# The sum over four heads of expert weights: on GpSimd, or in the PSUM accumulation of PE's transposes

## The edit

The three additions of heads on GpSimd are taken out. PE transposes each block of each head and accumulates the four transposes of a block in PSUM, 32 transposes a tile. The sum of the 64 extra columns now goes over all four heads at once on VectorE, and is added to column 1,023 of head 0 rather than copied over it.

```diff
-            def sum_pairs(s, q, pairs):
-                for h in pairs:
-                    pool.wait_ge(b["act"], HEADS * s + h + 2)
-                    pool.tensor_tensor(picked[:, q, h], picked[:, q, h], picked[:, q, h + 1], ALU.add)\
-                        .then_inc(b["sum1"], 1)
-
-            def sum_rest(s, q):
-                pool.wait_ge(b["sum1"], 2 * s + 2)
-                pool.tensor_tensor(picked[:, q, 0], picked[:, q, 0], picked[:, q, 2], ALU.add)\
-                    .then_inc(b["sum2"], 1)
-
             def step_b(t, q, live):
-                if 3 in live:
-                    sum_pairs(t - 3, 1 - q, (0,))
                 if 0 in live:
                     ln_rstd(pool, q, t, b["ve"], b["rstd"])
-                if 3 in live:
-                    sum_pairs(t - 3, 1 - q, (2,))
-                    sum_rest(t - 3, 1 - q)
                 if 1 in live:
                     grids(t - 1, 1 - q)
...
                 if B2:
-                    dve.wait_ge(b["sum2"], s + 1)
-                    dve.tensor_reduce(tail[:, r:r + 1], picked[:, r, 0, HID - 1:GRID], AX.X, ALU.add)\
+                    dve.wait_ge(b["act"], HEADS * s + HEADS)
+                    dve.tensor_reduce(tail[:, r:r + 1], picked[:, r, :, HID:GRID], AX.XY, ALU.add)\
                        .then_inc(b["tail"], 1)
                 if B1:
                     weigh(p, q, 1)
                 if B2:
                     dve.wait_ge(b["tail"], s + 1)
-                    dve.tensor_copy(picked[:, r, 0, HID - 1:HID], tail[:, r:r + 1]).then_inc(b["last"], 1)
+                    dve.tensor_tensor(picked[:, r, 0, HID - 1:HID], picked[:, r, 0, HID - 1:HID], tail[:, r:r + 1], ALU.add)\
+                       .then_inc(b["last"], 1)
...
                         for m in range(4):
-                            last = pe.transpose((banks[7] if g else banks[0])[:, m * P:(m + 1) * P],
-                                                picked[:, r, 0, (4 * g + m) * P:(4 * g + m + 1) * P], ident[:, :])
+                            for h in range(HEADS):
+                                last = pe.matmul((banks[7] if g else banks[0])[:, m * P:(m + 1) * P],
+                                                 picked[:, r, h, (4 * g + m) * P:(4 * g + m + 1) * P], ident[:, :],
+                                                 is_transpose=True, start=(h == 0), stop=(h == HEADS - 1))
                         last.then_inc(b["st"], 1)
```

More of the change, by code:

```diff
@@ L323, in build @@
         b = sems("b", "ve rstd xn xT xTs sim simS mx cand ext t8 nm d8 e8 z rz grid dots "
-                      "pick pickx ex zz act sum1 sum2 tail last st sts up act2 y x")
+                      "pick pickx ex zz act tail last st sts up act2 y x")
         c = sems("c", "ones ve rstd xn ab xT xTs kv vb kex k1 kvm kvms qT qex q1 den deni "
@@ L988, in step_c @@
                     if isinstance(t, int) and t <= 2:
-                        act.wait_ge(b["sum1"], 2 * T)
+                        act.wait_ge(b["st"], 2 * T)
                     act.wait_ge(c["kv"], s + 1)
```

## What the kernel has to compute

```python
sim = jnp.einsum('pbthn,hkpn->pbthk', q, keys)
scores_xy, idx_xy = jax.lax.top_k(sim, K)                 # K = 8, per head
...
scores, pk = jax.lax.top_k(all_scores, K)                 # the best 8 of 8 x 8 pairs
indices = jnp.take_along_axis(all_idx, pk, axis=-1)
de = down_embed[indices]
ue = up_embed[indices]
w = jax.nn.silu(jnp.einsum('btd,bthkd->bthk', hidden_states, de) * jax.nn.softmax(scores, axis=-1))
experts_states = jnp.einsum('bthk,bthkd->btd', w, ue)     # sums over heads h and picks k
dense = jnp.einsum('bti,di->btd', jax.nn.silu(jnp.einsum('btd,id->bti', hidden_states, W_up)), W_down)
return dense + experts_states
```

## The kernel as it stood

| | before |
|---|---|
| device time, median of 3 runs | 799.61 us (798.88 to 800.79) |
| span of the profiled execution | 796.8 us |
| PE busy | 666.5 us (84%) |
| VectorE (DVE) busy | 599.3 us (75%) |
| GpSimd (POOL) busy | 472.1 us (59%) |
| ScalarE (ACT) busy | 388.6 us (49%) |
| the sums in `sum_pairs` (L440), 32 | 81.4 us, 2546 ns each |
| the grids (L431), 64 | 153.9 us, 2434 ns each |
| the transposes of `picked` (L1153), 128 | 28.2 us busy, 56.6 us idle before them |

### Profiler output for the unedited kernel

How to read it: one execution, slowest core, us unless ns; L and a number is a source line. 1 busy time by engine, 2 the same in 40 slices (tenths; PEclk the granted TensorE clock), 3 DMA queues, 4 the chain that set the end, 5 groups by cost and what they waited for, 6 DMA issues and landing times.

```text
span 796.8 us, 13109 instructions
## 1 busy us (share of the span) xinstructions
PE 666.5 (84%) x3588; PEld 546.7 (69%) x3589; DVE 599.3 (75%) x1435; ACT 388.6 (49%) x750; POOL 472.1 (59%) x428
## 2 busy tenths in 40 slices
PE   6898397988777887777886799999835999999994
PEld 5785174676555676555675678888625899999993
DVE  3786999999999999999999358899854455545540
ACT  3442575765666765666766445555510333223321
POOL 2114678766787666787677416777621555566551
PEclk9999789988889988889989799999955999999998
DMA  6522000000000000000000065656020111111120
GB/s 235 198 76 67 0 1 0 1 1 1 0 0 0 0 0 0 0 0 0 0 1 0 1 232 185 197 171 225 22 69 13 38 52 54 55 52 47 46 48 8
DMA packets 19729, 41.73 MB, mean 52 GB/s; under 512 B 4014, under 2 KB 12207, under 8 KB 19057
## 3 DMA queue, kind: packets, MB, share of 16 engines
q1 hardware_dynamic: 14400, 26.24, 10.2%
q0 software_dynamic: 3312, 8.13, 3.7%
q10 hardware_dynamic: 1984, 6.98, 2.5%
HBM read 37.14 MB, written 5.11 MB: 53 GB/s over the span
## 4 chain that ended last, share of the span: by engine, by line
PE 49%; DVE 28%; issue 13%; DMA 5%; POOL 2%; ACT 1%; DVEq 1%; SPq 0%; POOLq 0%; ACTq 0%
PE bank L1294 8%; DVE region L592 7%; DVE region L584 7%; PE bank L1160 6%; PE bank L1104 5%; PE table_dots L1280 4%; DMA region<-tokens,index_in 4%; DVE xn L347 3%; PE bank L1280 3%; PE bank L1153 3%; PE bank L1212 2%; PE bank L1043 2%; PE bank L1214 2%; DVE region L586 2%; PE bank L1194 2%
## 5 line engine op out<-in xcount | busy, mean ns | idle before, releaser
L431 POOL TENSOR_TENSOR region<-region 128x1024 f32<-128x1024 f32 x64 | 153.9, 2434 | 10.0 <-ACT region L928 10.0
L592 DVE TENSOR_TENSOR region<-region 128x1088 f32<-128x1088 f32 x64 | 156.8, 2452 | 0.0
L352 POOL TENSOR_TENSOR rstd<-ve,neg_half 128x1 f32<-128x1 f32 x71 | 39.3, 554 | 166.8 <-DVE ve L343 166.8
L901 ACT ACTIVATE region<-region,rz 128x1088 f32<-128x1088 f32 x64 | 75.2, 1201 | 64.4 <-DVE region L592 64.4
L440 POOL TENSOR_TENSOR region<-region 128x1088 f32<-128x1088 f32 x32 | 81.4, 2546 | 30.9 <-ACT region L901 30.9
L1294 PE MATMUL bank<-region 128*128 x368 | 83.4, 380 | 0.8 <-DVE region L822 0.8
L1104 PE MATMUL bank<-region 128*128 128x256 f32 x256 | 82.0, 479 | 0.8 <-DVE xs L600 0.8
L584 DVE SCALAR_TENSOR_TENSOR region<-region,table_dots 128x1024 f32<-128x1024 f32 x64 | 81.3, 1271 | 1.0 <-issue 0.8
L1153 PE MATMUL bank<-ident,region 128*128 128x128 f32 x128 | 28.2, 393 | 56.6 <-DVE region L630 56.6
L1294 PEld LDWEIGHTS bank<-region 128*128 128x128 f32 x368 | 68.1, 190 | 9.5 <-issue 1.2
L1104 PEld LDWEIGHTS bank<-region 128*128 128x128 f32 x256 | 61.9, 250 | 18.0 <-issue 6.7
(11 more groups left out here) (197 smaller groups left out, 1476.0 us busy)
## 6 DMA issues: line engine op xcount, KB each, us to landing
region<-in_w SPq DMA_DIRECT2D x32, 512.0 KB, 4.8
ctxb<-in_ctxT SPq DMA_DIRECT2D x32, 128.0 KB, 2.1
xs<-in_x SPq DMA_DIRECT2D x16, 128.0 KB, 2.3
tokens<-xs SPq DMA_DIRECT2D x16, 128.0 KB, 4.4
region<-in_demb ACTq DMA_DIRECT2D x1, 1024.0 KB, 4.9
region<-in_wup ACTq DMA_DIRECT2D x1, 1024.0 KB, 4.7
region<-in_wdn ACTq DMA_DIRECT2D x1, 1024.0 KB, 5.5
region<-in_uemb ACTq DMA_DIRECT2D x1, 1024.0 KB, 4.8
```

The costliest lines, as they stand in the source:

```text
L431: pool.tensor_tensor(grid[:, r, h, 0:HID].rearrange("p (a b) -> p a b", b=NK), simS[:, r, h * NK:h * NK + NX].unsqueeze(2).to_broadcast([P ...
L592: dve.tensor_tensor(picked[:, r, h], picked[:, r, h], grid[:, r, h], ALU.mult).then_inc(b["zz"], 1)
L901: act.activation(picked[:, q, h], picked[:, q, h], ACT.Silu, scale=rz[:, q, h:h + 1])\
```

## Expected

The prediction took a PE and VectorE loop of about 24 us a tile as the bound: 2.8 - 0.5 = 2.3 us times about 15 tiles, 34 us, less 5 at the end; 799.6 + 29 = 829 us, range 814 to 840.

## On the chip

New time over old: 1.0571, so slower.

The changed kernel took 845.05 us (median of 4 runs, 843.66 to 845.48), the kernel before beside it 800.2 us: a ratio of 1.0571, 95% interval 1.054 to 1.0602. It is slower by 45 us. The profiled execution has a span of 843.2 us.

A forecast was written before the change was run, and what follows sets the result against it.

The forecast's parts named there:

- the loop that sets the period: Feed-forward stage, about 24 us a tile: VectorE's weights, PE's transposes, second dense half and experts' product, then VectorE's result add.
- the last VectorE work before PE's transposes would come 0.5 us earlier in each tile: VectorE before the transposes: earlier grids bring it forward up to 0.8 us, the longer tail sum takes back some 0.3.
- PE's part of the loop: PE, each tile: 32 transposes cost 4.5 us more, the dense half at full clock 1.7 less; 2.8 us longer.
- The end of the stage: Last tile, which nothing overlaps: no longer waits for two GpSimd sums of 2.5 us, 5 us back.
- The sum: Feed-forward loop: 2.8 - 0.5 = 2.3 us a tile, times about 15 tiles, 34 us.
- The way to the other side: PE's clock stays full or rises sooner, its part stays as long; about 793 us. Chance of faster 0.09.
- The direction: Whole kernel: slower 0.88, the same 0.03, faster 0.09.

## Review

### Why the prediction was wrong

The kernel became 45 us slower, 3.4 us in each tile of mid-stage, because the change added to the loop that sets the period: PE's part of it, from its first transpose to VectorE's add of the result, became 2.4 us longer (8.91 to 11.29) by 24 more transposes, and a new addition of one element on VectorE, for which PE waits, took 1.7 us more than the copy that it replaced. Earlier grids gave 0.7 us back. The prediction, 829 us in a range of 814 to 840, had the first and the last of these and not the second.

**The step that failed: that the last VectorE work before PE's transposes would come 0.5 us earlier in each tile.** The prediction had the grids start up to 0.8 us earlier and took 0.3 back for the longer tail sum; the new addition of one element is not in its sum, so it stood at nothing. PE's start came 15.98 us into the period instead of 14.98, 1.0 us later. The earlier grids did bring 0.73 us, as the kernel before without GpSimd's sums shows, and the longer tail sum took back at most 0.1 (PE's start 14.33 us into the period with the longer sum and a copy, 14.25 without both), but the addition took 1.85 us, until GpSimd's fourth grid had ended. That is the main cause of the missed range: the changed kernel with a memset and a copy in place of the addition took 820.24 us where the changed kernel took 845.05, and the kernel before with nothing but the copy turned into the addition took 817.75 us beside 798.37. An addition that reads two operands from SBUF waited for GpSimd's instruction, a copy and a memset at the same place did not (0.14 and 0.06 us), and with no grid running the addition took 0.15 us. The profile before had rows for it: `weigh`, a product of two SBUF operands that takes 1.27 us with GpSimd idle, took 2.98 and 2.85 us beside the grids.

The Trainium skill, "SBUF — State Buffer", section "SBUF: two separate sides", says that VectorE and GpSimd share a port pair under an exclusive lock, that a VectorE operation with two SBUF inputs wants it against a GpSimd operation that reads SBUF, and that the loser "fully blocks". This case's traces agree: 1.85 us for one element, ending 0.02 us after the grid (328.75 against 328.73).

**PE's part of the loop.** Predicted 2.8 us longer a tile: 6.5 us for 32 transposes that begin at half clock, and 1.7 us back from the half of the dense product behind them, which then runs at full clock. Measured 6.00 us and 1.65 back (3.54 to 1.89), and 2.4 us in all (11.29 against 8.91). The mechanism was right; the clock returned after 4.7 us where 5.1 was taken. With 32 transposes in place of 8 and all else as before the kernel took 828.27 us beside 798.37. But the size of this cost is not a constant. It was 1.66 us a tile there, and 3.10 us between two kernels that had neither GpSimd's sums nor the addition. The work itself is constant: PE's part, its length times its mean granted clock, is 6.4 us with 8 transposes and 9.0 us with 32 in every one of 54 tiles (nine in each of six kernels), and to that comes half of the time at half clock, which was 5.07 us a tile before, 4.62 after and 3.13 in the kernel before with 32 transposes.

The Trainium skill, "TensorE: Matmul & The Clock Gate", section "Part 4: PE-mode transpose", says that the clock gate does not engage for transposes, as they do not count as busy in the same way. The trace disagrees, and the measurement decides: the clock went from 0.50 to 1.00 in a stretch in which PE had done nothing but transposes for 4.7 us.

**The end of the stage.** Predicted 5 us back, from two sums that the last tile no longer waits for. VectorE had waited only 3.06 us for them there, and its copy or addition for the last tile started 3.8 us after its add of the second last result before and 0.8 after, 3.0 earlier. But PE still had half of the dense product to do: its last transposes started 4.01 us after that add before and 2.37 after, 1.6 earlier, and took 3.66 us where 8 had taken 1.09. From that add to the end of the experts' product it was 10.3 us before and 11.2 after, so nothing came back there.

**The sum.** Predicted 2.3 us a tile; measured 27.27 - 23.89 = 3.4, which PE's +2.4, the grids' -0.7 and the addition's +1.7 make up. From the first result added to the last, the trace before has 339.68 us and after 384.38, 45 us more as measured: 40.2 in the first twelve periods and 4.5 in the last three. The way to the other side, a clock that stays full and about 793 us, did not come: PE's part was 11.14 to 11.36 us in nine tiles of mid-stage, with 4.3 to 4.7 of them at half clock. Its number was not what its own terms give: with PE's part as long as before, 0.5 us earlier in 15 tiles and 5 us at the end make about 787 us.

**The direction was right, and so was the loop.** GpSimd's 122 us less of busy time (472.1 to 349.8) moved the start of PE's part by 0.73 us a tile, and the change put more work and a new wait into the loop. The sums were not free, though: with nothing but them left out, and so without three heads' experts in the result, the kernel before took 772.05 us beside 798.37.

### What to carry to other kernels

When a change swaps a small instruction for another form (copy for add), price it by what else runs at that moment, not by its length: ask whether it now reads two SBUF operands while GpSimd works, and whether another engine waits for its end. Work moved from an engine beside the critical loop to one in it is priced by what it adds to the loop, however long the first engine was busy: here 2.6 us a tile at full clock, against 0.73 us that the other engine gave back. Where the clock falls and returns within the loop, take the price of PE work as a range from rows at both levels, and compare lengths times granted clock: the times measured one by one did not add up here, and those products did.

### What the runs showed that was not expected

- One element took 1.85 us: VectorE's one-column addition waited for the rest of a GpSimd instruction in every tile of mid-stage, on the path that sets the period; with no grid running it took 0.15 us.
- In the kernel before with 32 transposes, PE's clock fell to half after 4.06 us of idle time in one tile and stayed full after 3.95 us in the next; 32 transposes took 5.16 and 3.71 us. In a third tile with 3.95 us of idle time it fell after PE had started again.
- Without GpSimd's sums PE's own part became shorter too (8.91 to 8.26 us a tile), although its instructions are the same; its time at half clock fell from 5.07 to 3.74 us a tile, and half of that difference is what was saved. Its idle time before the transposes fell from 4.05 to 3.29 us.
